# Gate logits computed expert-major and turned back to tokens

## The edit

The gate becomes the weights (eight columns) and `x1t` moves, 256 columns at a time, so that the logits come out as eight rows of 256 tokens. ScalarE copies those rows into a zeroed 128x256 buffer `logits_t`, and TensorE turns that buffer back in two 128x128 blocks, from which VectorE copies eight columns each. In the loop, the turn and the logit copy of a group stand at g = 0 of the group after; for that, one more group is written out ahead of TensorE's and VectorE's loops.

```diff
@@ gpsimd
+                pool.memset(logits_t[:, :], 0.0).then_inc(rows_zero, 1)
@@ tensor
                 def gate_logits(i):
                     pe.wait_ge(x1t_copied, i + 1)
+                    for c in range(DC):
+                        last = pe.matmul(mp[0:E, 0:GT], gate_sb[:, c, :], x1t[:, c, :], start=(c == 0), stop=(c == DC - 1))
+                    last.then_inc(gate_done, 1)
+
+                def turn_logits(i):
+                    pe.wait_ge(gate_copied, i + 1)
                     for t in range(TT):
-                        for c in range(DC):
-                            last = pe.matmul(mp[:, t * E:(t + 1) * E], x1t[:, c, t * P:(t + 1) * P],
-                                             gate_sb[:, c, :], start=(c == 0), stop=(c == DC - 1))
+                        last = pe.transpose(mp[:, GT + t * P:GT + (t + 1) * P], logits_t[:, t * P:(t + 1) * P], ident[:, :])
                     last.then_inc(logit_done, 1)
 
-                def group(i, first, last):
+                def group(i, first, last, turn=True):
...
                             scores(i + (g + 1) // KV, (g + 1) % KV)
+                        if g == 0 and turn:
+                            turn_logits(i - 2)
...
-                group(0, True, False)
+                group(0, True, False, turn=False)
                 pe.wait_ge(gate_loaded, 16)
-                with pe.Fori(1, NG - 1) as i:
+                group(1, False, False, turn=False)
+                with pe.Fori(2, NG - 1) as i:
                     group(i, False, False)
                 group(NG - 1, False, True)
 
+                turn_logits(NG - 2)
                 project_out(NG - 1, KV - 1)
...
                 gate_logits(NG - 1)
+                turn_logits(NG - 1)
@@ scalar
+                def copy_gate(i):
+                    act.wait_ge(gate_done, i + 1)
+                    need(act, logit_done, i)
+                    act.activation(logits_t[0:E, :], mp[0:E, 0:GT], ACT.Copy).then_inc(gate_copied, 1)
...
                         if g == 3 and not last:
                             v_hi_of(i + 1)
+                        if g == 3 and not first:
+                            copy_gate(i - 1)
...
                 copy_x1t(NG - 1)
+                copy_gate(NG - 1)
@@ vector
                 def copy_logits(i):
                     dve.wait_ge(logit_done, i + 1)
-                    dve.tensor_copy(logits[:, bass.ds(i * (TT * E), TT * E)], mp[:, 0:TT * E]).then_inc(logit_copied, 1)
+                    dve.tensor_copy(logits[:, bass.ds(i * (TT * E), TT * E)].rearrange("p (t e) -> p t e", t=TT),
+                                    mp[:, GT:].rearrange("p (t n) -> p t n", t=TT)[:, :, 0:E]).then_inc(logit_copied, 1)
...
-                            if not first:
-                                copy_logits(i - 1)
+                        if g == 0 and turn:
+                            copy_logits(i - 2)
                         if nearly:
                             if g % 2 == 0:
-
+                                dve.wait_ge(logit_copied, i - 1)
                                 select(dve, keep, step, g // 2, 0, EARLY)
...
                 group(NG - 1, False, True)
+                copy_logits(NG - 2)
```

More of the change, by code:

```diff
@@ L235, in attention_phase @@
         x1t = keep.x1t_cur
+        logits_t = local("logits_t", [P, GT])
         mask = local("mask", [P, P])
@@ L280, in attention_phase @@
             sem("x1t_done"), sem("x1t_copied"), sem("logit_done"), sem("logit_copied"))
+        gate_done, gate_copied, rows_zero = sem("gate_rows_done"), sem("gate_rows_copied"), sem("gate_rows_zero")
         mask_set = sem("mask_set")
@@ L721, in _ @@
                 group(0, True, False)
+                act.wait_ge(rows_zero, 1)
                 with act.Fori(1, NG - 2) as i:
@@ L920, in _ @@
                 split_q(2)
-                group(0, True, False)
-                with dve.Fori(1, NG - 2) as i:
+                group(0, True, False, turn=False)
+                group(1, False, False, turn=False)
+                with dve.Fori(2, NG - 2) as i:
                     group(i, False, False)
```

## The computation

```python
x = _layernorm(x + _L0_attn_ref(x, L0_attn_Wq, L0_attn_Wk, L0_attn_Wv, L0_attn_Wo), axis=-1)
...
gate_logits = jnp.einsum('bsd,ed->bse', x, gate_w)     # 4 x 1024 tokens, D = 256, 8 experts
topw, sel = jax.lax.top_k(gate_logits, TOP_K)
topw = jax.nn.softmax(topw.astype(jnp.float32), axis=1).astype(x.dtype)
...
x = _layernorm(x + _L0_ffn_ref(x, ...), axis=-1)
```

## Where the time went without the edit

| what | value |
|---|---|
| time, median of 3 runs | 1216.32 us (1216.07 to 1216.94) |
| the profiled execution's own time | 1219.35 us |
| its span in the profile | 1217.6 us |
| TensorE products, busy | 1176.8 us (97%), 8389 records |
| TensorE weight loads, busy | 1095.4 us (90%) |
| VectorE, busy | 892.7 us (73%) |
| ScalarE, busy | 665.2 us (55%) |
| GpSimd, busy | 86.3 us (7%) |

### One profiled run, no edit

The page is one execution under the profiler, slowest core; times in us unless marked ns, Lnnn a source line. Parts: engine busy times, 40 slices in busy tenths (PEclk is TensorE's granted clock), DMA queues, the critical chain, the costliest instruction groups (busy, mean ns, idle before and its releaser), DMA issues. The chain is left out here.

```text
span 1217.6 us, 24617 instructions
## 1 busy us (share of the span) xinstructions
PE 1176.8 (97%) x8389; PEld 1095.4 (90%) x8389; DVE 892.7 (73%) x2638; ACT 665.2 (55%) x1857; POOL 86.3 (7%) x111
## 2 busy tenths in 40 slices
PE   6999999999999999999999998899999999999996
PEld 6999999999999999999999997688888888888874
DVE  5776676676676676676676886778878788888876
ACT  5765665665665665665665664444444444444432
POOL 3000000000000000000000000210121111010000
PEclk9999999999999999999999998799999999999997
DMA  4131101101101101101101002000101011010001
GB/s 170 40 124 36 34 0 34 34 0 34 34 0 34 34 0 34 34 0 34 34 0 35 26 10 66 22 18 18 36 18 36 21 31 51 17 35 18 18 18 35
DMA packets 35259, 38.89 MB, mean 32 GB/s; under 512 B 2064, under 2 KB 30864, under 8 KB 35216
## 3 DMA queue, kind: packets, MB, share of 16 engines
q1 hardware_dynamic: 35216, 38.35, 9.5%
HBM read 25.76 MB, written 12.58 MB: 31 GB/s over the span
## 5 line engine op out<-in xcount | busy, mean ns | idle before, releaser
L617 ACT ACTIVATE attn_prob<-attn_neg_s,attn_neg_max 128x128 f32<-128x128 f32 x512 | 198.7, 390 | 118.6 <-DVE attn_neg_max L762 118.6
L96 PE MATMUL bank<-x1t_in,split_area 128*128 128x256 f32 x1920 | 245.9, 284 | 9.2 <-DVE split_area L738 7.5
L96 PEld LDWEIGHTS bank<-x1t_in,split_area 128*128 128x128 f32 x1920 | 233.0, 190 | 9.8 <-issue 9.4
L96 PE MATMUL bank<-attn_wo_sb,attn_o_sb 128*128 128x256 f32 x1536 | 192.1, 282 | 0.0
L96 PEld LDWEIGHTS bank<-attn_wo_sb,attn_o_sb 128*128 128x128 f32 x1536 | 183.9, 190 | 0.1
L1341 ACT ACTIVATE ffn_parts<-raw 128x512 fp32r<-128x512 f32 (+1 forms) x144 | 91.2, 633 | 166.7 <-DVE raw L1427 162.1
L738 DVE TENSOR_TENSOR turned<-bank,turned 128x512 fp32r<-128x512 f32 x128 | 82.4, 686 | 98.3 <-ACT turned L603 98.2
L603 ACT ACTIVATE turned<-bank 128x512 fp32r<-128x512 f32 x128 | 69.8, 595 | 128.6 <-PE bank L494 128.5
L483 PE MATMUL bank<-attn_kt,attn_q_sb 128*128 128x128 f32 x1024 | 125.0, 275 | 0.7 <-ACT attn_q_sb L625 0.7
L483 PEld LDWEIGHTS bank<-attn_kt,attn_q_sb 128*128 128x128 f32 x1024 | 119.4, 192 | 1.0 <-ACT attn_q_sb L625 0.9
L1389 DVE TENSOR_TENSOR ffn_parts<-raw,ffn_parts 128x512 fp32r<-128x512 f32 (+1 forms) x144 | 100.4, 699 | 20.8 <-ACT ffn_parts L1341 19.2
(11 more groups left out here) (157 smaller groups left out, 1794.8 us busy)
## 6 DMA issues: line engine op xcount, KB each, us to landing
attn_xt_raw<-x_t SPq DMA_DIRECT2D x16, 256.0 KB, 2.7
attn_x_res<-x SPq DMA_DIRECT2D x16, 256.0 KB, 2.9
x_dram<-x_cur SPq DMA_DIRECT2D x16, 256.0 KB, 3.0
x1t_dram<-x1t_cur SPq DMA_DIRECT2D x16, 256.0 KB, 2.1
x1t_in<-x1t_dram SPq DMA_DIRECT2D x8, 512.0 KB, 3.6
ffn_x_res<-x_dram SPq DMA_DIRECT2D x8, 512.0 KB, 3.8
out<-ffn_summed SPq DMA_DIRECT2D x7, 512.0 KB, 3.1
raw<-wq SPq DMA_DIRECT2D x4, 512.0 KB, 8.4
```

Of the source, the lines that this page charges most:

```text
L96: last = eng.matmul(out, stationary(a, c), moving(b, c), start=start and m == 0, stop=stop and m == n - 1, skip_group_check=True)
L617: last = act.activation(out, src, ACT.Exp, bias=neg_max[:, n:n + 1], scale=-1.0, accum_out=row_sum[:, n:n + 1])
```

## Forecast, written ahead of the run

The prediction took TensorE to bound the attention loop: +0.27 us per group over 15 groups made +4.0 us, the serial last group +1.2 us, together +5.2 us, so 1221.5 us, range 1215.0 to 1224.5.

## Measured

New time over old: 1.0045, so close to no change.

The changed kernel takes 1221.39 us (median of 7 runs, 1219.9 to 1224.25) against 1216.32 us before (7 runs, 1215.16 to 1217.23): 5.07 us more by the medians, a ratio of 1.0045 with a 95% interval of 1.0032 to 1.0059. It is slower, by 3.9 to 7.2 us.

The account below looks back on a forecast made before the run.

Parts of the forecast that it names:

- TensorE sets the pace in the loop: Attention loop: TensorE busy all 51 us, VectorE 34.92, ScalarE 30.66, so added TensorE time reaches the end and the copies hide.
- The new gate costs 0.86 us by its columns: Gate, per group: four records of 256 moving columns at about 0.21 us each, 0.86 us instead of 0.81.
- the old 0.81 us were weight loads: Old gate, per group: eight records of about 0.10 us, priced as weight loads since only eight columns move.
- Two turns cost 0.22 us: TensorE, per group: two more turns cost 0.22 us, priced from eight turns of probabilities taking 0.87 us.
- the 0.27 us per group: Attention loop: gate and turns take 1.08 us instead of 0.81, +0.27 a group, +4.0 us over 15 groups.
- The last group adds 1.2 us: Serial last group: copy 0.4, turns 0.3, two handovers 0.2 us, with some loss by a lower clock: +1.2 us.
- the 0.3 added for a low clock: Last group's chain: some loss by a lower clock, included in the +1.2 us without a figure of its own.
- The way to the other side: Gate: 256 columns cost 0.11 us a record, 15 groups give back 2.3 us, about 1215.2 us; within 0.2% had chance 0.23.
- the last group hidden as well: Same cheap-column case with the tail hidden: 1213.8 us, called barely faster; faster by over 0.2% had chance 0.07.

## Afterwards

### Why the prediction was right

The prediction said 1221.5 us, slower by 5.2; measured were 1221.39 us and 5.07 more, and 4.96 more on another chip. The main cause is TensorE's own time: it has no gap in the attention loop, and a group took 45.94 us instead of 45.67 from one x1 turn (the turn of the layer norm's result, once per group) to the next, 3.94 us over 14 groups. With the old products put back in the new places the distance was 45.67 us again and the kernel took 1216.96 us beside 1217.05 of the kernel before. The mechanism was right; that the sum came within 0.3 us owes something to errors that cancel.

- *TensorE sets the pace in the loop, ScalarE's extra copy and the moved logit copy are hidden.* Right. The later logit copy and the written-out group alone changed nothing that can be measured (ratio 0.9998, 0.9987 to 1.0010), and in the changed kernel's loop TensorE shows no wait before the turns that need ScalarE's copy.
- *The new gate costs 0.86 us by its columns instead of 0.81.* The rule was right: with half of the columns the gate fell from 0.96 to 0.54 us, so 256 columns make 0.85 us. The size was somewhat low, since some 0.1 us of fixed time comes with it: 0.96 in all, and the new products without turns made a group 0.15 us longer, where 0.05 was forecast. That the old 0.81 us were weight loads was not tested by itself; eight columns a record are too few to make that price by the same rule.
- *Two turns cost 0.22 us.* Too high: the turns made up the rest of a group's 0.27 us, 0.12. The price had been taken from eight turns of probabilities in a row, 0.11 each. The two errors cancel, and the 0.27 us per group came out as forecast by this luck.
- *The last group adds 1.2 us.* Right in kind, 0.34 us too high: the stretch from the end of the result's copy to the logit copy grew from 1.15 to 2.01 us, 0.86. The copy, the turns and the handovers had been put at 0.9 us and came to that; the 0.3 added for a low clock did not come, as the granted clock was 1.00 there. With the new products alone, without copy and turns, the stretch was 1.12 us. With the last group's gate alone done the old way it was 1.15 us again, and from the logit copy to the end there were 460.1 us, as in the changed kernel run on the same chip, so by the traces this delay reaches the end; the medians of these two, 1221.32 and 1221.15 us, do not show it.
- *The way to the other side, that a record of 0.107 us is only a weight load and 256 columns are cheap.* It did not happen: 128 columns more cost 107 ns a record. (With the last group hidden as well, its terms give 1214.0 us and not the 1213.8 written, which would have been within 0.2% and not faster.) The Trainium skill, "TensorE: Matmul & The Clock Gate", section "Back-to-back issue gap", gives 262 cycles for 256 columns and names no operand type; worked out at 2.4 GHz, as an estimate, that is about 109 ns, and taken for a float32 record it would have made the rival hold. For plain float32 the measurement decides: the columns cost about twice that rate, and no run here tests the figure for another type.

Added up from the traces: 3.94 us in the loop, 0.53 in the last distance (18.45 against 17.92 us with the old products) and 0.86 in the last chain make 5.3 us, beside 5.07 and 4.96 measured. The forecast had 0.27 for the last distance and 1.2 for the chain, two more errors that cancel in part. The clock, which the prediction had in the last chain alone, moves single runs by more than any of its small terms: the kernel before alone ran from 1215.04 to 1219.73 us on one chip, the fastest at a granted clock of 0.989 and the slowest at 0.984 over the span. The new products without turns rose by only 0.7 us in time though their loop was 2.46 us longer; their clock was 0.991 to 0.993 against 0.984 to 0.989. That the clock made up the difference is argued, and why more was granted there stays open.

### What to carry to other kernels

Swapping weights and moving rows trades weight loads for moving columns; where TensorE has no gap, count both in records of the operand type at hand, and add whatever turns the result back. Here weight loads fell by 14.8 us and the kernel became 5 us slower. Read the price of a change in a full loop as the distance between two equal instructions of neighbouring groups: it showed 0.27 us of 45.67 to the hundredth, where busy times showed nothing and spans were blurred by the clock.

### What the runs showed of the hardware

- In plain float32, 128 moving columns more cost a record 0.107 us at the full clock (a group of 45.94 against 45.51 us, with four such records), which is 2 cycles of 2.4 GHz per column.
- Two turns of 128x128 between other products lengthened a group by 0.12 us, 0.06 each, where eight in a row took 0.87 us, 0.11 each. Why is open.
- The low clock at the passage to the expert phase is worth some microseconds of a single run: the last distance of groups took 21.21 us where the granted clock of 740 to 760 us was 0.76, and 17.92 us with the same products in a run where it was 1.00 from 735 to 754 us.
